# Causal masks inside one row half of the array, and an expert pipeline with its stages further apart

## What was changed

In attention the mask of a max bank is added by two matmuls with 64 rows that lie in the same row half as the bank's scores, in place of one with 128 rows. The first adds the mask for rows 0 to 63 of each diagonal block over its whole width, the second for rows 64 to 127 from column 64 on. In a bank with two heads the second head's key blocks are swapped, so that both diagonal blocks are neighbours. `plan` now puts two units with their max banks in a row, then a `pv` and one or two jobs. The numbers of score and max banks stay two and four.

In the experts the four segments become one list of 208 tiles without a break between them. Inputs are transposed two steps ahead instead of one (`TURNED`), hidden values two steps behind instead of one (`HIDDEN`), and down products three instead of two (`DOWN`), with three buffers for `xT` and `hid` and two `x_ps` banks; the routing's prefix sums go through `h_ps` at step 0. GpSimd begins the second half's scatter at step 20 instead of 16.

```diff
+def causal_constants():
+    row, col = np.arange(P)[:, None] % ROWS, np.arange(P)[None, :]
+    half = np.stack([col == row, col == row + ROWS], axis=1).astype(np.float32)
+    first = np.where(col > row, NEG, 0).astype(np.float32)
+    second = np.where(col[:, 0:ROWS] > row, NEG, 0).astype(np.float32)
+    mask = np.concatenate([first, first, second, np.zeros((P, ROWS), np.float32), second], axis=1)
+    return bf16_bits(half), bf16_bits(mask)
...
 def plan(g):
-    score = "unit0 unit1 pv0 unit2 unit3 unit4 pv1 unit5 unit6 pv2 unit7 pv3 unit8 unit9".split()
...
+    for n in range(UNITS // 2):
+        for u in (2 * n, 2 * n + 1):
+            in_order += [f"unit{u}", f"max{MAX_AT[g] + u}"]
+        if n < QUAD:
+            in_order.append(f"pv{n}")
+        in_order += after[n]
     return in_order
...
                     for h, i, col in blocks:
                         rows, slot = rows_of(h, MAX_ROW)
-                        pe.matmul(bank[:, col:col + (i + 1) * P], q[rows, slot, i * P:(i + 1) * P],
-                                  ks[rows, slot, 0:(i + 1) * P], start=True, stop=False, skip_group_check=True)
-                    at, mask = ((3 * P, slice(0, P)), (2 * P, slice(0, 2 * P)), (P, slice(P, T)))[n % 10 // QUAD]
-                    pe.matmul(bank[:, at:T], identb[:], causal[:, mask], start=False, stop=True,
-                              skip_group_check=True).then_inc(S["max_ready"], 1)
+                        parts_of = [(col, 0, i + 1)] if kind < 2 or col == 0 else [(col, 1, 2), (col + P, 0, 1)]
+                        for at, k0, k1 in parts_of:
+                            pe.matmul(bank[:, at:at + (k1 - k0) * P], q[rows, slot, i * P:(i + 1) * P],
+                                      ks[rows, slot, k0 * P:k1 * P], start=True, stop=False, skip_group_check=True)
+                    rows = rows_of(blocks[0][0], ROWS)[0]
+                    at, wide = ((3 * P, P), (2 * P, 2 * P), (P, 2 * P))[kind]
+                    pe.matmul(bank[:, at:at + wide], halves[rows, 0, :], causal[rows, 0:wide], start=False, stop=False,
+                              skip_group_check=True)
+                    pe.matmul(bank[:, at + ROWS:at + wide], halves[rows, 1, :], causal[rows, 2 * P:P + ROWS + wide],
+                              start=False, stop=True, skip_group_check=True).then_inc(S["max_ready"], 1)
...
-LEAD = 3
+LOAD, TURNED, HIDDEN, DOWN = 5, 2, -2, -3
...
+KINDS = [SHARED] * CT + [ROUTED] * NSLOT + [SHARED] * CT
+WHICH = [*range(CT), *range(NSLOT), *range(CT, NTILE)]
+STEPS = range(-LOAD, len(KINDS) - DOWN + NORM_LAG + 6)
...
-        xT = [sb(f"xT{n}", [P, 2, P], F32R) for n in range(2)]
+        xT = [sb(f"xT{n}", [P, 2, P], F32R) for n in range(3)]
-        hid = [sb(f"hid{n}", [P, NCH * P]) for n in range(2)]
+        hid = [sb(f"hid{n}", [P, NCH * P]) for n in range(3)]
-        x_ps, h_ps, y_ps, prefix = ps("x_ps"), ps("h_ps"), ps("y_ps"), ps("prefix")
+        x_ps = [ps(f"x_ps{n}") for n in range(2)]
+        h_ps, y_ps = ps("h_ps"), ps("y_ps")
...
+                    at = step + TURNED
+                    if tile_at(at)[0]:
+                        pe.wait_ge(xs_loaded[at % TURN], 16 * (at // TURN + 1))
+                        pe.transpose(x_ps[at % 2][:, 0:P], xs[:, at % TURN, 0:C], ident[:]).then_inc(S["x_ready"], 1)
+                    at = step + HIDDEN
+                    if tile_at(at)[0]:
+                        pe.wait_ge(S["hid_done"], at + 1)
...
-                    if seg is SEGMENTS[0] and n >= CT // 2 and seg.has(n):
-                        pool.wait_ge(S["x_ready"], at + 1)
+                    if 20 <= step < CT:
+                        pool.wait_ge(S["x_ready"], step + 1)
                         scatter_next()
```

More of the change, by code:

```diff
@@ L160 @@
 MAX_AT = (10, 20, 30, 0)
-JOBS = (("xt", "q", "k", "qr", "kr"), ("y0", "y1", "y2", "y3", "v"), ("yn", "o", "rt", "ln", "x1t"), ("m", "mr", "lg"))
+JOBS = (("xt", "q", "k", "qr", "kr"), ("y0", "y1", "y2", "y3", "v"), ("yn", "o", "ln", "x1t"), ("m", "mr", "lg"))
 def plan(g):
-    score = "unit0 unit1 pv0 unit2 unit3 unit4 pv1 unit5 unit6 pv2 unit7 pv3 unit8 unit9".split()
+    in_order = []
     jobs = list(JOBS[g])
[L168 to L179, removed]
+    after = {0: jobs[0:1], 1: jobs[1:2], 2: jobs[2:3], 3: jobs[3:4], 4: jobs[4:]}
+    if g == 2:
+        after = {0: ["yn"], 1: ["o"], 2: ["rt"], 3: ["ln"], 4: ["x1t"]}
+    elif g == 3:
+        after = {0: ["m"], 1: ["mr"], 2: [], 3: ["lg"], 4: []}
+    for n in range(UNITS // 2):
[4 more added lines that the diff above has]
+        in_order += after[n]
     return in_order
@@ L352, in attention @@
         ident = sb("ident", [P, P])
-        identb = sb("identb", [P, P], BF16)
-        causal = sb("causal", [P, T], BF16)
+        halves = sb("halves", [P, 2, P], BF16)
+        causal = sb("causal", [P, 2 * P + 3 * ROWS], BF16)
         zeros = sb("zeros", [P, RW])
@@ L940, with tile_at, mixed_at @@
 SHARED, ROUTED = "shared", "routed"
-LEAD = 3
+LOAD, TURNED, HIDDEN, DOWN = 5, 2, -2, -3
 NORM_LAG = 3
[L945 to L972, removed]
-SPLIT_EVERY = 2
+HELD = 6
+KINDS = [SHARED] * CT + [ROUTED] * NSLOT + [SHARED] * CT
+WHICH = [*range(CT), *range(NSLOT), *range(CT, NTILE)]
+STEPS = range(-LOAD, len(KINDS) - DOWN + NORM_LAG + 6)
+MIX = ((CT + CSLOT + 4, 2), (CT + NSLOT + 4, 1))
+SPLIT_EVERY = 2
+def tile_at(at):
+    return (KINDS[at], WHICH[at]) if 0 <= at < len(KINDS) else (None, None)
+def mixed_at(step, lag):
+    for chunk, (first, every) in enumerate(MIX):
+        turn, rest = divmod(step - first, every)
+        if rest == 0 and 0 <= turn - lag < CT:
+            return chunk * CT + turn - lag
+    return None
 def experts(nc, io, dram, keep):
@@ L1037, in experts, with split_at @@
         STORED = 16 * (CSLOT // TURN)
[L1039 to L1047, removed]
+        def split_at(step):
+            turn, rest = divmod(step - 1, SPLIT_EVERY)
+            return divmod(turn, 2) if rest == 0 and 0 <= turn < 2 * NE else None
         with nc.Block() as block:
@@ L1052, in _ @@
             def _(dve):
-                for n in range(2):
+                for n in range(3):
                     dve.memset(hid[n][:, F:], 0.0).then_inc(S["const_set"], 1)
@@ L1114, in _ @@
                     keep_rest(NE, w)
[L1116 to L1126, removed]
+                for step in STEPS:
+                    kind, n = tile_at(step)
+                    if kind:
+                        dve.wait_ge(S["silu_done"], step + 1)
+                        dve.wait_ge(S["up_ready"], step + 1)
+                        if step >= len(hid):
+                            dve.wait_ge(S["h_ready"], step + 1 - len(hid))
+                        dve.tensor_tensor(hid[step % len(hid)][:, 0:F], gate[step % 2][:], up_ps[step % 2][:, 0:F],
+                                          ALU.mult).then_inc(S["hid_done"], 1)
+                    at = step + TURNED
+                    kind, n = tile_at(at)
+                    if kind:
+                        x = xT[at % len(xT)]
+                        dve.wait_ge(S["xT_kept"], at + 1)
+                        dve.tensor_tensor(x[:, 1, :], x_ps[at % 2][:, 0:P], x[:, 0, :].bitcast(F32),
@@ L1127, in body @@
                                           ALU.subtract).then_inc(S["xT_rest"], 1)
-                        if seg.kind == ROUTED:
-                            dve.tensor_scalar(row_i[:, seg.first + n + 1:seg.first + n + 2], xs[:, slot, C:RW], -1.0, None,
+                        if kind == ROUTED:
+                            dve.tensor_scalar(row_i[:, n:n + 1], xs[:, at % TURN, C:RW], -1.0, None,
                                               ALU.add).then_inc(S["row_ready"], 1)
[L1131 to L1148, removed]
+                    at = step + DOWN
@@ new lines, in _ @@
+                    kind, n = tile_at(at)
+                    if kind == SHARED:
+                        dve.wait_ge(S["y_ready"], at + 1)
+                        dve.tensor_tensor(total[:, n, :], y_ps[:, 0:C], x1[:, n, 0:C], ALU.add).then_inc(S["y_taken"], 1)
+                    if split_at(step):
+                        keep_rest(*split_at(step))
+                    if step == 1:
+                        dve.wait_ge(S["prefix_ps"], 2)
+                        dve.tensor_copy(prefix[:], h_ps[:]).then_inc(S["prefix_kept"], 1)
+                        dve.wait_ge(S["prefix_kept"], 1)
+                    elif step < 0 or 2 <= step < 18:
+                        next(route, None)
+                    elif 18 <= step < 32:
+                        next(weighing if step < 26 else choosing, None)
@@ L1154, in add_choice @@
                                                  ALU.mult, ALU.add).then_inc(S["mixed" if n else "mix_half"], 1)
-                    tile, tile_before = seg.token(n, 0), seg.token(n, 1)
+                    tile, tile_before = mixed_at(step, 0), mixed_at(step, 1)
                     if tile is not None:
@@ L1187, in _ @@
```

(144 more changed lines are left out.)

72 lines of the change are left out of this document (31 added, 41 removed).

## The computation

```python
q = x @ q_w + q_b; k, v = split(x @ kv_w + kv_b)           # 16 heads of 8
att = q @ k.T / sqrt(8) + slope[h] * (key - query)
att = softmax(where(key <= query, att, -inf))
x = layernorm(x + (att @ v) @ o_w + o_b)
ffn = lambda g, u, d: (silu(x @ g.T) * (x @ u.T)) @ d.T      # 128 -> 352 -> 128
top2 = the two largest of softmax(x @ gate_w.T), scaled to sum 1
x = layernorm(x + ffn(shared) + sum(top2[e] * ffn(expert[e]) for e in top2))
```

## The kernel as it stood

| | before |
|---|---|
| time, median of 3 runs (lowest to highest) | 1349.17 us (1347.25 to 1350.87) |
| profiled execution: its own time, its span | 1346.87 us, 1345.1 us |
| PE, DVE, ACT, POOL busy, share of the span | 88%, 63%, 56%, 51% |
| PEld (weight loads) busy | 55% |
| mean granted clock of TensorE | 0.942 |
| mask matmuls, line 590: number, busy time | 640, 180.5 us |
| reductions of max banks, line 901: number, mean | 640, about 685 ns |
| exponentials, line 691: number, mean | 640, 594 ns |

### Profiler output for the unedited kernel

One profiled execution on the slowest core, in us unless ns is written; L12 is line 12 of the kernel. 1 busy time (PEld: TensorE's weight loads), 2 busy tenths in 40 slices (PEclk: granted clock), 3 DMA queues, 4 the chain that ended last, 5 costly groups with the idle time before them and its releaser, 6 DMA issues. The chain is left out here.

```text
span 1345.1 us, 27867 instructions
## 1 busy us (share of the span) xinstructions
PE 1189.9 (88%) x8980; PEld 733.6 (55%) x8980; DVE 849.1 (63%) x2260; ACT 759.0 (56%) x1639; POOL 683.3 (51%) x1150
## 2 busy tenths in 40 slices
PE   1799999999999988999999882999999999999995
PEld 0233343334333433333434232998988989999894
DVE  1587888888877798878888112763333335555485
ACT  1026666666666665666666541665644656666452
POOL 0014444354534443677676640044777537777365
PEclk9978999999998998999999665999999999999898
DMA  5524443344333422543351104122222223333242
GB/s 91 68 46 74 66 69 56 59 66 79 51 62 58 82 45 47 88 86 68 72 82 46 45 21 161 31 58 57 78 77 77 68 64 100 104 104 91 71 122 69
DMA packets 129373, 96.24 MB, mean 72 GB/s; under 512 B 20592, under 2 KB 124278, under 8 KB 128786
## 3 DMA queue, kind: packets, MB, share of 16 engines
q1 hardware_dynamic: 119394, 72.39, 28.3%
q0 software_dynamic: 8704, 16.87, 4.0%
q10 hardware_dynamic: 1136, 5.21, 1.1%
HBM read 33.67 MB, written 31.60 MB: 49 GB/s over the span
## 5 line engine op out<-in xcount | busy, mean ns | idle before, releaser
L691 ACT ACTIVATE probs<-scores 128x512 f32<-128x512 f32 x640 | 365.0, 594 | 179.4 <-PE scores L606 177.9
L754 POOL TENSOR_SCALAR_AFFINE_SELECT probs<-probs 128x256 f32<-128x256 f32 (+1 forms) x640 | 238.9, 384 | 289.4 <-ACT probs L691 281.7
L587 PE MATMUL maxed<-kstack,qstack 52*128 52x512 bf16 (+3 forms) x1024 | 262.4, 318 | 30.4 <-DMA kstack<-parts 27.9
L606 PE MATMUL scores<-qstack,kstack 64*128 64x128 bf16 (+3 forms) x1024 | 252.2, 313 | 29.6 <-ACT probs L691 20.8
L1122 DVE TENSOR_TENSOR e_hid<-e_gate,e_up_ps 128x352 f32<-128x352 f32 x208 | 107.9, 519 | 209.4 <-ACT e_gate L1310 198.7
L901 DVE TENSOR_REDUCE maxA<-maxed 128x4 f32<-128x512 f32 x256 | 172.4, 685 | 82.1 <-PE maxed L590 78.2
L622 PE MATMUL pv<-probs,vaug 128*32 128x512 f32 (+3 forms) x2048 | 204.7, 475 | 0.0
L606 PEld LDWEIGHTS scores<-qstack,kstack 64*128 64x128 bf16 x1024 | 65.5, 94 | 236.6 <-ACT probs L691 154.0
L1361 POOL DMA_INDIRECT y_tokens<-e_raw,e_row_i x144 | 145.4, 1010 | 88.8 <-ACT e_raw L1327 50.5
L901 DVE TENSOR_REDUCE maxB<-maxed 128x4 f32<-128x512 f32 x256 | 169.0, 684 | 26.4 <-PE maxed L590 24.9
L590 PE MATMUL maxed<-causal,identb 128*128 128x128 bf16 (+2 forms) x640 | 180.5, 282 | 0.0
(11 more groups left out here) (143 smaller groups left out, 1497.9 us busy)
## 6 DMA issues: line engine op xcount, KB each, us to landing
qstack<-parts SPq DMA_DIRECT2D x192, 64.0 KB
kstack<-parts SPq DMA_DIRECT2D x192, 64.0 KB
x_sorted<-zeros SPq DMA_DIRECT2D x16, 580.5 KB, 11.6
e_xs<-x_sorted SPq DMA_DIRECT2D x144, 64.5 KB
e_raw<-y_tokens SPq DMA_DIRECT2D x64, 128.0 KB, 2.2
e_xs<-x_all SPq DMA_DIRECT2D x64, 64.5 KB
xin<-in_x SPq DMA_DIRECT2D x16, 256.0 KB, 3.1
xres<-in_x SPq DMA_DIRECT2D x16, 256.0 KB, 3.3
```

The costliest lines, as they stand in the source:

```text
L587: pe.matmul(bank[:, col:col + (i + 1) * P], q[rows, slot, i * P:(i + 1) * P], ks[rows, slot, 0:(i + 1) * P], start=True, stop=False, skip_ ...
L606: last = pe.matmul(scores[n % SB][:, col:col + width], ks[rows, slot, kt * P:(kt + 1) * P], q[rows, slot, kt * P:T], start=True, stop=True)
L691: act.activation(probs[g % 2][:, u * T:(u + 1) * T], scores[(UNITS * g + u) % SB][:], ACT.Exp).then_inc(S["exp_done"], 1)
L754: pool.affine_select(out=view, in_=view, compare_op=ALU.is_ge, fill=0.0, base=0, pattern=pattern, channel_multiplier=-1).then_inc(S["maske ...
```

## Timing with the edit

The edit saved 3.9% of the run time.

The changed kernel takes 1297.21 us (median of 9 runs, 1290.63 to 1303.51), the kernel before on the same chips 1349.03 us (10 runs): a ratio of 0.9612, with a 95% interval of 0.9583 to 0.9642, 52 us faster. The profiled execution took 1297.79 us, its span 1296.0 us.

A forecast was written before the change was run, and what follows sets the result against it. The prediction took TensorE to set attention's pace, busy 649 of 710 us, with the experts already near its pace. Gains of 60 us in attention and 12 us in the experts gave 1277 us, range 1230 to 1325 us.

The forecast's parts named there:

- Changes of row mode cost about 107 ns each: Attention masks: each switch of the array between 64 and 128 rows loses about 107 ns, 214 ns per mask, 137 us in all.
- 106 us of TensorE's time, net: Attention: 137 us of row changes saved over 640 masks, less 31 us for streaming 116 more columns per bank.
- 60 us of it reach the end: Attention: of 106 us of TensorE time only 60 us shorten the kernel, held back by VectorE, max banks and score banks.
- The experts gain 12 us: Experts: about 10 us over 72 tiles from longer distances, a few more from the vanished segment end, 12 us in all.
- The strongest way to the other side: Attention: in-order issue and waits on two score banks lengthen units by some 25 ns, to 1365 us; chance of slower 0.05.

## Afterwards

### Why the total came near and its two parts did not

The kernel became 52 us faster, 1349.03 to 1297.21 us, where 72 us had been forecast (1277 us, with a range from 1230 to 1325 us). **The main cause is split, by the two profiles: 27.4 us came from the experts, some 18 of them from tiles whose gate no longer waits for its transposed inputs, and 21.7 us from attention, where cheap masks and paired units help only together and where a falling clock gave most of the gain in the middle back.**

- *Changes of row mode cost about 107 ns each, and the new masks avoid them.* Right. A mask of 128 rows started 0.32 us after 512 columns of scores, a mask of 64 rows starts after 0.23 us. The wait of TensorE's weight loads ahead of the masks went from 135.6 to 11.1 us (60 to 700 us), and a unit whose bank has one block takes 0.31 us where it took 0.48 us. The Trainium skill, "TensorEngine Tiling (Array Packing)", Key Properties, says that changing the tiling mode drains TensorE; this trace agrees, by the 0.32 us with a change of mode and the 0.23 us without one.

- *That is 106 us of TensorE's time, net.* Too large. At places without a wait a unit saves 0.17 us (one block in its bank), 0.09 us (two blocks of one head) or 0.16 us (two heads): 4 x 0.17 + 4 x 0.09 + 2 x 0.16 = 1.36 us per ten units, 87 us over the 640. By TensorE's busy time, whose ends are modelled, a sequence at full clock fell from 40.55 to 36.93 us, 58 us over 16 sequences.

- *60 us of it reach the end, because VectorE would be over 90% busy, its bursts of jobs hold up the max banks and the score banks tie TensorE to the exponentials.* This is the step that failed. Attention gave 21.7 us: 3.0 up to the second sequence's projection of q, 7.2 over the fourteen sequence lengths from there to the sixteenth's (616.2 to 609.0 us), and 11.6 from there to the experts' first gate matmul. VectorE did not take over: its busy time stayed at 566 of 710 us, and with half of each reduction taken away the time fell by 32 us only. What TensorE gained it spent in part on other waits: from 60 to 660 us its idle time grew from 45.0 to 74.6 us, of which ahead of the transposes of the normalized tiles from 17.1 to 28.6 us, for ScalarE's exponentials, which the forecast had named, from 14.4 to 24.4 us, and for the row maxima that a DMA writes beside q from nothing listed to 10.8 us. At full clock a sequence fell by 2.05 us, from 43.25 to 41.20 us.

- *The clock was left out.* In mid-attention TensorE stood idle for 2.0 us per sequence, waiting for the layer norm (1.0 us before the change). In one such sequence the granted clock then fell to 1.2 GHz for 3.4 us, and after 6.8 us at 2.4 GHz once more, with no long wait ahead of it; from 60 to 660 us the mean went from 0.96 to 0.92. Fourteen sequences at 2.05 us would have been 29 us; 7.2 arrived. In these lengths TensorE was at half clock for 48 us before and 99 us after; half of the 51 us more, 26 us, is an estimate of the most that this can cost, and it covers the 22 us that are missing. With ten useless matmuls in that wait the kernel took 1280.62 us, 16.6 us less. In its profile, the fastest of four executions, the fourteen lengths were 596.5 us, 12.5 less than without them: more than half of what was missing came back by adding work. The Trainium skill, "TensorE: Matmul & The Clock Gate", "HAM oscillation — how this bites in real kernels", describes waits in a loop that make the matmuls behind them start at the low clock; there it is a DMA wait, here one of 2.0 us for VectorE, and the 3.4 us at 1.2 GHz behind it agree.

- *Nothing was said of masks and order apart.* The masks with the old order brought the first gate matmul from 838.5 to 836.3 us, the order with the old masks put it off to 856.1 us, both together brought it to 816.8 us. At full clock a sequence took 43.25 us before, 42.61 with the masks alone, 44.47 with the order alone and 41.20 with both. With the old masks the order's waits for jobs (22.8 us ahead of the transposes, before 17.1) come on top of those ahead of the masks (133.4 us). With the new masks the order lowers TensorE's busy time in a sequence from 37.88 to 36.93 us. The last 11.6 us, where the max banks run out and the pipeline empties, go with the order: 169.2 us from the last projection of q to the experts before, 169.6 with the masks alone, 157.7 with the order alone, 157.7 with both. How much of them is again the clock's is not shown; its mean there was 0.77, 0.76, 0.85 and 0.81.

- *The experts gain 12 us.* Too small, 27.4 us. The forecast took the last shared stretch, 2.18 us per tile, for TensorE's floor, and let the second routed stretch, 2.33 us, come down to it at most; but the window of that stretch holds a stop of 7.1 us at its end, and its tiles took 2.20 us. The shared stretch was no floor either: gate waited for its transposed inputs there too, hidden in the distance between the down product and gate, 0.63 us, and 0.70 us in the routed tiles. In a routed tile of before, VectorE's copy of the inputs ended at 1184.01 us and gate's weights were loaded from 1184.15 us, after the down product's last matmul had started at 1184.02 us; with the inputs ready a step earlier they load beside that matmul, the distance is 0.59 us and a tile takes 2.085 us. With the inputs turned one step ahead again, and all else as changed, the kernel took 1320.55 us and the experts 507.2 us, as long as before, though with tiles of 2.29 us. The ends of the segments are the smaller part: three stops of 5.8, 6.1 and 7.1 us from gate to gate became two of 3.3 and 5.9 us, some 7 us less beyond the tiles' own time, and some 9 us with the tiles behind them that ran at half clock. The routed tiles at 2.56 us, bound by GpSimd's two indirect DMAs, stayed as forecast, and the first routed stretch as a whole gained only 2.5 of 170.5 us.

- *The strongest way to the other side:* in-order issue and waits on two score banks. The waits are real, since the order with the old masks costs 17.6 us of attention, but with the new masks other matmuls do run beside a mask (last section), and a unit became shorter, not 25 ns longer.

That the total lies inside the range is partly luck: attention fell short by 38 us, the experts went over by 15 us, and the two misses have opposite signs.

### What to carry to other kernels

When one engine is relieved, ask what its free time does: here part of it became waits, the clock was down for longer, and mid-attention gained 7 us where its full-clock sequences promised 29. Look at whole periods at full and at low clock separately before judging a change, and try to fill a regular wait of TensorE with idle matmuls; here they cost nothing and gave 16.6 us. And don't take the fastest stage of a kernel for a floor: the distance between starts of neighbouring matmuls, compared with what their columns need, shows a late operand that the busy time hides.

### What was not expected of the hardware

Matmuls of one row half start before matmuls of the other half that stand ahead of them in the program. The program's order is scores of a unit, scores of its max bank, two masks, then the same for the next unit. The timeline of the changed kernel:

```profile
209.04 0.27 PE L595 MATMUL maxed<-causal,halves 64*128 64x256 bf16 x1
209.05 0.33 PE L591 MATMUL maxed<-kstack,qstack 52*128 52x384 bf16 x1
209.16 0.24 PE L597 MATMUL maxed<-causal,halves 64*128 64x192 bf16 x1
...
209.24 0.32 PE L613 MATMUL scores<-qstack,kstack 64*128 64x384 bf16 x1
```

The second bank's scores (209.05) start 0.19 us before the second unit's (209.24), though the program has them after it, and beside the first bank's masks (209.04 and 209.16), which lie in the other half. The Trainium skill, "TensorE: Matmul & The Clock Gate", "The mechanism", says that matmuls start in program order without exception; this trace shows another order, and the measurement decides. With the new masks and the old order it happens as well, where two units stand in a row; with the masks of 128 rows it does not occur from 60 to 660 us, in either order. It is what hides part of the masks, and the new order has more such pairs. That added matmuls which nobody reads make a kernel 16.6 us faster was the other surprise.
